# Router logits as four column strips in fp32, with a ring of maximum banks and split first loads in attention

**Profiler page.** One profiled execution on the slowest core, in us unless ns is written; L12 is line 12 of the kernel. 1 busy time (PEld: TensorE's weight loads), 2 busy tenths in 40 slices (PEclk: granted clock), 3 DMA queues, 4 the chain that ended last, 5 costly groups with the idle time before them and its releaser, 6 DMA issues. The chain is left out here.

```text
span 3995.4 us, 119838 instructions
## 1 busy us (share of the span) xinstructions
PE 3850.7 (96%) x48128; PEld 2213.3 (55%) x48128; DVE 3475.9 (87%) x6453; ACT 2579.0 (65%) x3018; POOL 579.9 (15%) x971
## 2 busy tenths in 40 slices
PE   7999994999999999999999999999999999799999
PEld 6888882344444444444444444444444444388888
DVE  6999984999999999999999999999999999277765
ACT  5454450377777777777777777777777777554444
POOL 3676665000000000000000000000000000011111
PEclk9999996799999999999999999999999999899999
DMA  3333335311111111111111111111111000111211
GB/s 99 107 123 112 106 118 101 44 26 39 36 26 39 26 36 39 29 34 31 36 27 38 36 29 36 26 39 39 23 41 26 23 18 7 51 64 63 68 64 37
DMA packets 160140, 196.05 MB, mean 49 GB/s; under 512 B 22304, under 2 KB 122272, under 8 KB 159776
## 3 DMA queue, kind: packets, MB, share of 16 engines
q1 hardware_dynamic: 159776, 190.31, 18.0%
HBM read 113.98 MB, written 75.50 MB: 47 GB/s over the span
## 5 line engine op out<-in xcount | busy, mean ns | idle before, releaser
L1141 DVE TENSOR_REDUCE b_maxes<-b_banks 128x1 f32<-128x512 f32 x4096 | 2550.4, 683 | 178.9 <-PE b_banks L1014 67.0
L1114 ACT ACTIVATE b_probs<-b_banks 128x1024 f32<-128x1024 f32 x2048 | 1984.0, 1021 | 772.0 <-PE b_banks L1071 766.3
L1014 PE MATMUL b_banks<-b_k_stack,b_q_stack 96*32 96x512 bf16 x16384 | 1495.4, 385 | 57.8 <-DMA b_k_stack<-qk_dram 41.2
L1071 PE MATMUL b_banks<-b_q_stack,b_k_stack 99*32 99x512 bf16 x16384 | 1269.5, 379 | 2.4 <-ACT b_probs L1114 2.4
L1031 PE MATMUL b_banks<-b_probs,b_v 128*32 128x512 f32 x8192 | 1072.6, 593 | 0.6 <-ACT b_probs L1114 0.6
L1014 PEld LDWEIGHTS b_banks<-b_k_stack,b_q_stack 96*32 96x32 bf16 x16384 | 483.7, 95 | 934.1 <-issue 377.2
L1071 PEld LDWEIGHTS b_banks<-b_q_stack,b_k_stack 99*32 99x32 bf16 x16384 | 487.4, 97 | 407.2 <-ACT b_probs L1114 22.4
L992 POOL TENSOR_TENSOR b_shift_parts<-b_shift,b_one 128x16 bf16<-128x16 f32 x64 | 14.2, 222 | 2629.2 <-DVE b_shift L1144 2629.2
L1031 PEld LDWEIGHTS b_banks<-b_probs,b_v 128*32 128x32 f32 x8192 | 272.5, 110 | 183.0 <-ACT b_probs L1114 1.6
L192 PE MATMUL a_banks<-w_w_hi,a_hT_hi 128*128 128x256 f32 x512 | 147.3, 288 | 3.5 <-DVE a_hT_lo L320 2.2
L192 PE MATMUL c_banks<-w_w_hi,c_hT_hi 128*128 128x256 f32 x512 | 145.5, 284 | 2.1 <-issue 2.1
(11 more groups left out here) (171 smaller groups left out, 4134.6 us busy)
## 6 DMA issues: line engine op xcount, KB each, us to landing
qk_dram<-a_parts SPq DMA_DIRECT2D x16, 1536.0 KB, 5.9
b_q_stack<-qk_dram SPq DMA_DIRECT2D x96, 256.0 KB, 4.2
b_k_stack<-qk_dram SPq DMA_DIRECT2D x96, 256.0 KB, 4.2
v_dram<-a_v_sb SPq DMA_DIRECT2D x16, 1024.0 KB, 4.3
b_v<-v_dram SPq DMA_DIRECT2D x64, 256.0 KB, 4.1
ctx_dram<-b_ctx_sb SPq DMA_DIRECT2D x64, 256.0 KB, 3.1
c_raw<-ctx_dram SPq DMA_DIRECT2D x16, 1024.0 KB, 5.1
b_q_stack<-b_shift_t SPq DMA_DIRECT2D x768, 1.0 KB
```

The costliest lines, as they stand in the source:

```text
L1014: last = pe.matmul(bank_of(place)[VW * c:VW * (c + 1), :], q_stack[0:SR, qat + VW * c:qat + VW * (c + 1)], k_stack[0:SR, kat:kat + CH], st ...
L1071: last = pe.matmul(banks[VW * c:VW * (c + 1), j, :], k_stack[:, kat + VW * c:kat + VW * (c + 1)], q_stack[:, qat:qat + CH], start=True, st ...
L1114: act.activation(probs[:, kb % 2, 2 * half:2 * half + 2, :], banks[:, 2 * half:2 * half + 2, :], ACT.Exp, scale=SCORE_SCALE).then_inc(exp_ ...
L1141: dve.reduce_max(maxes[:, pair, piece:piece + 1], bank_of(place), axis=X).then_inc(freed_s, 1)
```

**Old kernel.**

- time, median of 3 runs: 3997.66 us (3997.33 to 3998.88)
- profiled execution: its time, its span: 3997.95 us, 3995.4 us
- TensorE (PE) busy: 3850.7 us, 96%
- VectorE (DVE) busy: 3475.9 us, 87%
- ScalarE (ACT) busy: 2579.0 us, 65%
- GpSimd (POOL) busy: 579.9 us, 15%
- one load of queries or keys for attention, 256 KB: 4.2 us from issue to landing (median of 96)

**Computes.**

```python
def _L0_attn_ref(x, Wq, bq, Wk, bk, Wv, bv, Wo, bo):
    ...
    q = _apply_rope(q, cos, sin)
    k = _apply_rope(k, cos, sin)
    scores = jnp.einsum('bhqd,bhkd->bhqk', q, k) * scale
    attn = jax.nn.softmax(scores, axis=-1)
    ctx = jnp.einsum('bhqk,bhkd->bhqd', attn, v)
    ctx = ctx.transpose(0, 2, 1, 3).reshape(B, L, D)
    return ctx @ Wo.T + bo

def _L0_ffn_ref(x, router_w, w1, b1, w2, b2):
    ...
    router_logits = jnp.matmul(xt, router_w)
    router_probs = jax.nn.softmax(router_logits, axis=-1)
    top_k_probs, top_k_indices = jax.lax.top_k(router_probs, TOP_K)
    top_k_probs = top_k_probs / jnp.sum(top_k_probs, axis=-1, keepdims=True)
    ...
    expert_out = jnp.matmul(jax.nn.gelu(jnp.matmul(xt, w1) + b1), w2) + b2
    out = expert_out * jnp.sum(combine, axis=-1, keepdims=True)
    return out.reshape(B, S, H)
x = x + 0.5 * _L0_ffn_ref(_layernorm(x, axis=-1), L0_ffn_router_w, L0_ffn_w1, L0_ffn_b1, L0_ffn_w2, L0_ffn_b2)
x = x + _L0_attn_ref(_layernorm(x, axis=-1), L0_attn_Wq, L0_attn_bq, L0_attn_Wk, L0_attn_bk, L0_attn_Wv, L0_attn_bv, L0_attn_Wo, L0_attn_bo)
x = x + 0.5 * _L0_ffn_ref(_layernorm(x, axis=-1), L0_ffn_router_w, L0_ffn_w1, L0_ffn_b1, L0_ffn_w2, L0_ffn_b2)
```

**Change tried.** The router's weights stay one fp32 tensor padded to 32 columns. The logits of a token tile go to a strip of 32 columns of the array, so four tiles of 128 tokens fill 128 partitions of one bank; one transposition turns them all. In attention, every user of a maximum bank takes the next of three banks, across passes too, the transposition of the shifts is made as two column strips, VectorE's loop over passes is written out, and the first group's loads are split: the queries of the first pass, then the keys by head, then the other queries, each awaited where it is first used.

```diff
...
-    w.router = split_pair(sb, "router", [P, KD, P])
+    w.router = sb("router", [P, KD, VW])
...
-    f.logitsT = sb("logitsT", [P, CH])
+    f.logitsT = sb("logitsT", [P, P])
...
-    f.logits = f.tr[1].rearrange("p (t e) -> p t e", e=P)[:, :, 0:EXPERTS]
+    f.logits = f.tr[1][:, 0:P].rearrange("p (t e) -> p t e", e=VW)[:, :, 0:EXPERTS]
...
-    product(pe, f.up[1], lambda c, k: f.router[c][:, k, :], lambda c, k: f.xnT[c][:, k, :], KD).then_inc(f.logits_t_s, 1)
+    for n in range(2 * KD):
+        k, half = divmod(n, 2)
+        for t in range(TT):
+            last = pe.matmul(f.up[1][VW * t:VW * (t + 1), 0:P], f.router[:, k, :],
+                             f.xnT[half][:, k, t * P:(t + 1) * P].bitcast(F32), start=(n == 0), stop=(n == 2 * KD - 1))
+    last.then_inc(f.logits_t_s, 1)
...
-    for t in range(TT):
-        last = pe.transpose(f.tr[1][:, t * P:(t + 1) * P], f.logitsT[:, t * P:(t + 1) * P], f.ident[:, :])
-    last.then_inc(f.logits_s, 1)
+    pe.transpose(f.tr[1][:, 0:P], f.logitsT[:, :], f.ident[:, :]).then_inc(f.logits_s, 1)
...
-    act.activation(f.logitsT[:, :], f.up[1], ACT.Copy).then_inc(f.logits_taken_s, 1)
+    act.activation(f.logitsT[:, :], f.up[1][:, 0:P], ACT.Copy).then_inc(f.logits_taken_s, 1)
...
-    router_raw = sb("router_raw", [P, KD, EXPERTS])
...
-    ROUTER, W1, W2, WQKV, WO = range(5)
+    W1, W2, WQKV, WO = range(4)
     weights = (
-        (router, router_raw[:, :, :], w.router, EXPERTS),
         (w1, w1_raw, w.w1, FF),
         (w2, w2_raw, w.w2, D),
...
-    loaded_s = [sem(f"loaded_{name}") for name in ("router", "w1", "w2", "wqkv", "wo")]
+    loaded_s = [sem(f"loaded_{name}") for name in ("w1", "w2", "wqkv", "wo")]
+    router_s = sem("router")
...
+            sp.dma_start(w.router[:, :, 0:EXPERTS], router.rearrange("(k p) n -> p k n", p=P)).then_inc(router_s, 16)
...
-                        split(i, -1, ROUTER)
-                        pe.wait_ge(zeros_s, 2)
+                        if i == -1:
+                            pe.wait_ge(router_s, 16)
+                            pe.wait_ge(zeros_s, 1)
                         pe_logits(pe, f, i + 1)
...
-            for part in w.router:
-                act.activation(part[:, :, EXPERTS:P], w.ident[:, EXPERTS:P].unsqueeze(1).to_broadcast([P, KD, P - EXPERTS]),
-                               ACT.Copy, scale=0.0).then_inc(zeros_s, 1)
-            act_split(act, ROUTER)
+            act.activation(w.router[:, :, EXPERTS:VW], w.ident[:, EXPERTS:VW].unsqueeze(1).to_broadcast([P, KD, VW - EXPERTS]),
+                           ACT.Copy, scale=0.0).then_inc(zeros_s, 1)
             act_split(act, W1)
...
-                    dve_split(dve, ROUTER)
...
+    first_q_s = sem("first_q")
+    first_k_s = [sem(f"first_k{j}") for j in range(QUAD)]
...
     ctx_out_s = sem("ctx_out")
     LOADS = len(Q_PART) * 2 * 16
+    FIRST = len(Q_PART) * 16
+    def loaded(g):
+        return g * LOADS + FIRST
     ROWS = PARTS * QUAD * 16
     PLACES = (3, 7, 13)
-    def bank_of(place):
-        return banks[:, QUAD + 1 + place % NM, :]
+    def user(n, place):
+        if n == 0:
+            return place - (place > TURN)
+        return n * NU - 1 + (place if n < PASSES else 0)
+    def bank_of(n, place):
+        return banks[:, QUAD + 1 + user(n, place) % NM, :]
     def done(n, place):
-        if isinstance(n, int) and n == 0:
-            return place + 1 if place < TURN else place
-        if isinstance(n, int) and n == PASSES:
-            return n * NU
-        return n * NU + place
+        return user(n, place) + 1
     def bank_free(n, place):
-        first = isinstance(n, int) and n == 0
-        before = [p for p in range(place) if p % NM == place % NM and not (first and p == TURN)]
-        if isinstance(n, int) and n == PASSES:
-            return n * NU - 1
-        if before:
-            return done(n, before[-1])
-        return 0 if first else done(n - 1, max(p for p in range(NU) if p % NM == place % NM))
+        return user(n, place) - NM + 1
...
+            def load_first():
+                def rows_of(r, which):
+                    rows = ((Q_PART, K_PART)[which][r] * 2 + which) * D
+                    src = qk_dram[0:1, rows:rows + QUAD * HD, :].rearrange("b (j d) t -> d (b j) t", d=HD)
+                    dst = (q_stack, k_stack)[which][HD * r:HD * (r + 1), 0:SLOT].rearrange("p (j t) -> p j t", j=QUAD)
+                    return dst, src
+                for r in range(len(Q_PART)):
+                    dst, src = rows_of(r, 0)
+                    sp.dma_start(dst[:, :, 0:CH], src[:, :, 0:CH]).then_inc(first_q_s, 16)
+                for j in range(QUAD):
+                    for r in range(len(Q_PART)):
+                        dst, src = rows_of(r, 1)
+                        sp.dma_start(dst[:, j:j + 1, :], src[:, j:j + 1, :]).then_inc(first_k_s[j], 16)
+                for r in range(len(Q_PART)):
+                    dst, src = rows_of(r, 0)
+                    sp.dma_start(dst[:, :, CH:SEQ], src[:, :, CH:SEQ]).then_inc(stack_s, 16)
...
                 if qc == 0 and places[0] == PLACES[0]:
-                    wait(sp, stack_s, g * LOADS)
+                    wait(sp, stack_s, loaded(g - 1))
...
-            for piece in range(LOADS // 16):
-                load_rows(0, piece, 0)
+            load_first()
...
+                bank = bank_of(n, place)
                 for c in range(QUAD):
-                    last = pe.matmul(bank_of(place)[VW * c:VW * (c + 1), :], q_stack[0:SR, qat + VW * c:qat + VW * (c + 1)],
+                    last = pe.matmul(bank[VW * c:VW * (c + 1), :], q_stack[0:SR, qat + VW * c:qat + VW * (c + 1)],
                                      k_stack[0:SR, kat:kat + CH], start=True, stop=True)
                 last.then_inc(user_s, 1)
...
                 pe.wait_ge(parts_s, n)
                 pe.wait_ge(freed_s, bank_free(n, TURN))
-                pe.transpose(bank_of(TURN)[:, 0:P // 2].bitcast(BF16), shift_parts[:, :], ident_b[:, :]).then_inc(user_s, 1)
+                turned = bank_of(n, TURN)[:, 0:P // 2].bitcast(BF16)
+                for c in range(2):
+                    last = pe.transpose(turned[VW * c:VW * (c + 1), :], shift_parts[:, VW * c:VW * (c + 1)], ident_b[:, :])
+                last.then_inc(user_s, 1)
...
+            def await_first(place):
+                pair, piece = divmod(place - (place > TURN), KP)
+                if place == 0:
+                    pe.wait_ge(first_q_s, FIRST)
+                if pair % TT == 0 and piece == 0:
+                    pe.wait_ge(first_k_s[pair // TT], FIRST)
             def users(todo, count):
                 while count and todo:
@@ -1047,8 +1078,10 @@
                         turn(n)
                     else:
                         count -= 1
-                        if place == 0:
-                            pe.wait_ge(stack_s, (n // QC + 1) * LOADS)
+                        if n == 0:
+                            await_first(place)
+                        elif place == 0:
+                            pe.wait_ge(stack_s, loaded(n // QC))
                         unit(n, place, slot, at)
...
-                dve.tensor_copy(shift_t[:, :], bank_of(TURN)[0:PARTS * PAIRS, 0:P // 2].bitcast(BF16)).then_inc(freed_s, 1)
+                dve.tensor_copy(shift_t[:, :], bank_of(n, TURN)[0:PARTS * PAIRS, 0:P // 2].bitcast(BF16)).then_inc(freed_s, 1)
...
-                    dve.reduce_max(maxes[:, pair, piece:piece + 1], bank_of(place), axis=X).then_inc(freed_s, 1)
+                    dve.reduce_max(maxes[:, pair, piece:piece + 1], bank_of(n, place), axis=X).then_inc(freed_s, 1)
...
-            pass_max(0)
-            pass_max(1)
-            with dve.Fori(1, PASSES // 2) as half:
-                for part in range(2):
-                    pass_max(2 * half + part)
+            for n in range(PASSES):
+                pass_max(n)
             turned(PASSES)
```

**Forecast.** The prediction took the matrix engine (TensorE) to set the pace in both feed-forward stages and attention. It summed 3997.7 - 60 (router) - 27 (first loads) - 10 (ring and turned shifts) to about 3900 us, range 3868 to 3938.

**Effect.**

| | before | after |
|---|---|---|
| time, median | 3998.27 us (3997.33 to 4000.14, 4 runs) | 3939.11 us (3937.16 to 3941.81, 4 runs) |
| profiled execution: its time, its span | 3997.95 us, 3995.4 us | 3938.45 us, 3936.5 us |
| TensorE busy | 3850.7 us, 96% | 3817.8 us, 97% |
| VectorE busy | 3475.9 us, 87% | 3459.6 us, 88% |
| ScalarE busy | 2579.0 us, 65% | 2568.8 us, 65% |

A forecast was written before the change was run, and what follows sets the result against it.

The forecast's parts named there:

- the router's: Both feed-forward stages: cheaper router products and transpositions save 2.2 us a chunk, 70 us over 32 chunks, counted as 60 us.
- the ring's: Steady attention: the ring of banks and the turned shifts together save 10 us, as TensorE idles only 10.7 us there.
- the first loads: Start of attention: the first maxima's 41.2 us wait shrinks to about 10 us plus 4 us of fixed delay, saving 27 us.
- The price of what leaves TensorE's queue: Router, per chunk: six full-width products of about 0.41 us, 2.46 us, and three of four 0.278 us transpositions, 0.83 us, go.
- The price of what comes in: Router, per chunk: four overlapping strip products cost about one transposition, 0.28 us, so four quartets cost 1.1 us.
- That TensorE's queue sets the pace: Both feed-forward stages and attention: the matrix engine is busy nearly throughout, so what leaves its queue should mostly leave the span.
- 15% off for waits: Router stages: TensorE idles some 6%, so some saving turns into waiting for other engines; 85% of 70 us counted, 60 us.
- The prediction's other reason: Steady attention: a drained array around the full-width turn of the shifts may hide a little more than the 10.7 us idle.

**Why the prediction was wrong in its size.**

The prediction was 3900 us, 98 us less; measured were 3939.11, 59 less. The direction and the kinds of gain were right. Of its three terms the router's was far too large, the ring's was too small, and that of the first loads was somewhat too large; the ring's surplus of 11.7 us hid part of the router's shortfall of some 45, and nothing in the prediction foresaw that.

**Main cause of the measured outcome.** Of the 59 us, attention brought 44.3: the split first loads 22.5, and the ring of banks for the row maxima, in which every user takes the next of three banks across passes too, 21.7. The router brought only 14.6 by the stages of the two traces, and 17.3 with the router's part put into the kernel before alone (3980.65 us). The router's gain is small because its six full-width products cost TensorE 1.4 us a chunk and not 2.46, while the sixteen strip products still take 0.88 us and the changes of shape around them cost some 0.3 more than before.

**The price of what leaves TensorE's queue (the step that failed).** The prediction took six full-width products at their mean duration, 0.41 us, and four transpositions of the logits at 0.278. These durations overlap. From start to start a full-width product took 0.23 to 0.24 us, and three transpositions less saved 0.33 us instead of 0.83. With the six products made twice the kernel took 4046.7 us, 1.4 us more a chunk in both stages, where mean durations would have given 2.46. So the predicted saving of 2.2 us a chunk became 0.52 on the timelines and 0.54 to 0.57 in the interval between chunks: about 45 of the 60 us were never there. The page of a profile warns that matmuls are pipelined and that their ends are modelled. The Trainium skill, in "Perfetto Trace Analysis", section "Identifying the Most-Contended Engine", says that the busy share of matmuls is not a good measure of how close a kernel is to the roofline, because pipelined instructions look smaller in the trace. This case's trace agrees that the busy time misleads, but in the other direction: records of 0.40 us start every 0.23 us, so they look larger than what they cost.

**The price of what comes in.** Four quartets, each of four overlapping products on strips, were put at 1.1 us. They take 0.88 (with them made twice: 3966.89 us, 0.88 more a chunk), and the changes of shape around them come on top: 0.18 us late into the strips, 0.24 us late out of them (the full-width products before lost 0.09 us in this way: 1.49 us on the timeline, 1.40 when doubled). That makes 1.3 us, so this term was near. The Trainium skill, in "TensorEngine Tiling (Array Packing)", section "Key Properties", says that a change of the tiling mode drains the array; the delays around the router agree with it, though no run here separates a drain from other causes, and in attention a full-width transposition between strips cost no more than one made in strips.

**That TensorE's queue sets the pace.** This held for the products: doubled, they came out in the time in full, in both stages. It held for the transpositions in the last stage (one instead of four: 0.32 us less a chunk) but hardly in the first (0.07 us less), where TensorE then stands at its wait for VectorE's maxima. In the full change VectorE's residual instruction ahead of these maxima takes 0.48 us instead of 1.34, as it no longer starts just behind a GpSimd instruction, and the whole 0.57 us a chunk comes out there. The prediction took 15% off for waits, as it read TensorE as idle for 6% of each of these stages. Part of that was the wait at the change of stage: within the first stage it is 3.6% (505.31 of 524 us busy). The missing gain did not go into waits.

**First loads.** The prediction took the whole wait of 41.2 us as loading and left 14. After the change 18.9 us are left, a gain of 22.3 instead of 27. In both kernels 11.2 us lie between TensorE's last product of the first stage and the issue of the first load (644.14 to 655.35 before, 638.55 to 649.77 after), and the split of the loads did not change them. From issue to the first product it fell from 30.0 to 7.7 us. With the split loads and VectorE's written-out loop in the kernel before it took 3979.23 us, 18.7 less, and the stretch from the first load to the first turned shifts fell from 72.15 to 49.95 us. So what is left of the loading is less than the 14 us counted; what was missed is the 11.2 us before it.

**Ring.** The prediction counted 10 us, from the 10.7 us that TensorE stands idle in steady attention. The ring brought 21.7, 0.345 us for each of 63 passes. The stall at the end of each pass of maxima was 0.36 us, of which the records show 0.18 as idle, since the modelled tails of earlier products cover the rest. That it is the ring is shown by two runs: with the loads split, VectorE's loop written out and the banks still by place, 63 passes took 2670.7 us (2668.2 before), and with the whole change but the transposition of the shifts full-width as before they took 2648.8 (2646.5 after). The prediction's other reason, that the full-width transposition of the shifts hides time, did not show.

**What to carry to other kernels.**

Price a matmul that is to go or to come by the interval between starts in a timeline at the place where it stands, never by its mean duration or by a group's busy time, which overlap; a run that makes the same instructions twice gives this price and tells at once whether it is on the path. A small, equal stall in every pass of a long loop is found by the intervals between one instruction of each block (2.60 us, and about 2.95 in two of sixteen), and it can be worth more than its idle time in the records. Before a wait for a load is put down to the load, look when it was issued. And work that leaves one engine's queue can turn the order of two other engines' instructions, which changes what of the gain comes out.

**What the runs showed of the hardware.**

In attention, a block with the transposition of the shifts takes 0.33 to 0.35 us more than one without, whether they are transposed in one full-width piece between products on strips of 32 columns (2.93 against 2.60 us) or as two strips (2.95): there the change of shape made no difference to the time, unlike around the router. What makes these 0.35 us was not tried.

One and the same VectorE instruction with two operands of 128x256 in the first stage took three durations, by its start against a GpSimd instruction of 1.16 us: 0.48 us when it started 0.12 us ahead, 1.34 us when it started 0.10 us behind, and 0.82 us when it started 0.62 us behind (with the six router products made twice). Behind GpSimd's instruction it ended 0.27 to 0.28 us after that one's end in the record, as if it had waited for it; where VectorE was ahead, GpSimd's instruction took 1.40 us. No run here names what the two share.

In both kernels one block of the first pass took 6.5 us instead of 2.6 (6.55 before, 6.53 after), with TensorE standing still for 3.8 and 3.4 us for no reason that the records name.
